# Attention scores of four heads in one run, summed over the rotation's two parts in PSUM, and a mean square by products with a column of ones

## The chip, the cores and the metric

One core of a Trainium2 chip runs the whole kernel in one launch. The metric is device time in microseconds (us). The engines are TensorE (PE in the profile; PEld is its weight load), VectorE (DVE), ScalarE (ACT), GpSimd (POOL) and SyncE (SP, which only issues transfers).

## The reference

`x` is 128 batches of 128 tokens of 128 numbers, `adj` a 128x128 matrix per batch. There are two residual layers, each on a layernorm of `x`:

```
x = x + gnn(layernorm(x), adj)        agg = eps*h + adj @ h
                                      h1 = agg @ W1 + b1                      (512 wide)
                                      out = silu(h1 * rsqrt(mean(h1^2) + 1e-6) * rms_weight) @ W2 + b2
x = x + ffn(layernorm(x))             hn = rmsnorm(x) * ln1_w
                                      q = hn @ wq.T  (4 heads of 32),  k, v = hn @ wk.T, hn @ wv.T  (2 heads of 32)
                                      q = q*cos + rotate_half(q)*sin;  k = k*cos + rotate_half(k)*sin
                                      scores = q @ k.T / sqrt(32), causal;  y = softmax(scores) @ v
                                      x = x + y @ wo.T
                                      flat = rmsnorm(x) * ln2_w;  the best two of 8 experts by a router
                                      x = x + sum of gate * (silu(flat @ w1.T) * (flat @ w3.T)) @ w2.T
```

Everything is float32.

## The kernel before

**Two stages.** In the first, 32 groups of four batches (512 tokens, `COLS`) go through GNN, attention and router, and each token's row is scattered in DRAM to the lists of its two experts. In the second, 272 tiles of 128 rows go through the experts, whose results are added to the output by indirect transfers. The change lies in the first stage.

**The pipeline of the first stage.** `pipelined` (L226) gives each engine a fixed list of steps for one turn of a loop, and each step has a letter for the group it works on: Z is the group after the turn's, A the turn's own (GNN), B the one before (normalisation, q, k, v, scores, maxima), C two before (softmax, attention, output projection), D three before (router, ranks, scatter). Each engine does its list strictly in order; semaphores are the only link between engines. No planner moves anything: the order within a turn is what the lists (L438 GpSimd, L580 ScalarE, L879 VectorE, L1168 TensorE) say. The turns from 4 to 30 are a hardware loop; the ones around it are written out.

**VectorE's list** in a turn: copies of transposed probabilities (L797), the normalised rows of B, the product with the Gram matrix (`gram_product`, L687), statistics of Z, `ms_out` (L690), `yT_out`, `ropes_k` (L757), `choose` (routing of D), `ropes_q` (L770), `x2_out` (L740), slots and gates of D, scaling of GNN chunks 0 and 1 (L706), maxima of two heads (L784), scaling of chunks 2 and 3, maxima of the other two heads, layernorm of Z, the first residual sum of A.

**TensorE's list**: aggregation, transposes of probabilities, the Gram product, transposes, attention (`attend`, L1113, four heads in four column groups of 32), `rsum_turn`, `mean_square` (L1016), transposes of D, `keys` (L1066), `router` (L1143), `queries_values`, `project`, `ranks`, `spread`, GNN chunks 0 and 1 (`hidden_1`, L1041), `scores_1` (heads 0 and 1), chunks 2 and 3 (`hidden_2`, L1046), `scores_2` (heads 2 and 3), the second GNN product (`gnn_out`, L1052).

**The mean square.** The mean square of the 512 hidden values is taken from the 128-wide aggregate by a Gram matrix: `agg_gram` holds, with the feature on the partition and 512 tokens along the row, terms whose sum over the features is wanted for each token. TensorE transposes it into the PSUM bank `pa[2]` (four 128x128 transposes), VectorE sums each token's 128 terms (L693) and clamps and shifts the sums (L697). GpSimd takes the power -1/2, ScalarE widens it, TensorE spreads it into columns, and VectorE multiplies chunks 0 to 3 with it.

**The rotation.** `queries_values` makes q and its rotated half in two PSUM banks. `ropes_q` multiplies them by cos and sin into `rope_q[:, 0]` and `rope_q[:, 1]` and adds the two into `qT` (L778). `ropes_k` does the same for the keys, in one product for both parts, and writes each key head to the row groups of its two query heads in `kT`.

**The scores.** For each head the causal mask is laid into the head's own bank `pb[1 + h]` by a bf16 product with the identity (L1086), and four products (one per batch, 32 rows of `qT` against 32 rows of `kT`, in the row group of the head) add to it (L1090). Each of these float32 products is issued as two passes. `s_psum` counts two runs per group, and the maxima of two heads wait for each.

**Around it.** In `hidden_1` the second chunk's product waits for x2 of group C (`x2_done`), because it overwrites the bank that x2 is read from. ScalarE's list after x2 is: squares of x2 (L554), the layernorm rows of B (L541), the four SiLUs of A (L500). `gnn_out` waits for all four. GpSimd sends eight scatters per turn (L434) when slots and gates are done, then takes the power for B's normalised rows (L403).

Of the kernel before, what the change touches and what calls it, by code (L numbers as in the profile page):

```python
# [8 lines left out]
ALU = mybir.AluOpType  # L9
ACT = mybir.ActivationFunctionType  # L10
X_AXIS = mybir.AxisListType.X

BATCHES, TOKENS, DIM = 128, 128, 128
PER_GROUP = 4
GROUPS = BATCHES // PER_GROUP
COLS = PER_GROUP * TOKENS
GNN_HID = 512
GNN_CHUNKS = GNN_HID // 128
HEADS, KV_HEADS, HEAD_DIM = 4, 2, 32
# [39 lines left out]
def gnn_attention_moe(nc, t):  # L59
    ctx = ExitStack()  # L60
    with ctx:
        def sb(name, shape, dt=F32):
            return ctx.enter_context(nc.sbuf_tensor(name, shape, dt))

        def bank(name):
            return ctx.enter_context(nc.psum_tensor(name, [128, COLS], F32))

        def sem(name):
            return ctx.enter_context(nc.semaphore(name))


        def packed(name):

            sizes = [int(np.prod(shape)) for _, shape in PACKS[name]]
            tile = sb(f"{name}_pack", [128, sum(sizes)])
            views, at = [], 0
            for (_, shape), size in zip(PACKS[name], sizes):
                view = tile[:, at:at + size]
                views.append(view.rearrange("p (a b) -> p a b", a=shape[0]) if len(shape) == 2 else view)
                at += size  # L80
            return tile, views
# [7 lines left out]
        ones = sb("ones", [128, 128])  # L89
# [6 lines left out]
        ms_base = sb("ms_base", [128, 1])  # L96
        ms_least = sb("ms_least", [128, 1])
# [22 lines left out]
        ln1 = sb("ln1", [128, PER_GROUP, DIM])  # L120
        agg = sb("agg", [128, COLS])
        agg_gram = sb("agg_gram", [128, COLS])
        ms_sum = sb("ms_sum", [128, PER_GROUP])
        ms = sb("ms", [128, PER_GROUP])
        rrms = sb("rrms", [128, PER_GROUP])
        rrms_wide = sb("rrms_wide", [128, PER_GROUP, 128])
# [13 lines left out]
        hnT = sb("hnT", [128, COLS])  # L140
        rope_k = sb("rope_k", [128, COLS])
        rope_q = sb("rope_q", [128, 2, COLS])
        qT = sb("qT", [128, COLS])
        kT = sb("kT", [128, COLS])
        v = sb("v", [128, PER_GROUP, KV_HEADS, HEAD_DIM])
        neg_max = sb("neg_max", [128, HEADS, PER_GROUP])
# [54 lines left out]
        pa = [bank(f"pa{i}") for i in range(3)]  # L201
        pb = [bank(f"pb{i}") for i in range(5)]
# [3 lines left out]
        def S(name):  # L206

            if name not in sems:
                sems[name] = sem(name)
            return sems[name]  # L210
# [415 lines left out]
        def _(dve):  # L626
# [34 lines left out]
            def per_batch(ap):  # L661
                return ap.unsqueeze(1).to_broadcast([128, PER_GROUP, 128])
# [27 lines left out]
            def ms_out(a):  # L690
                dve.wait_ge(S("ms_psum"), a + 1)
                dve.wait_ge(S("ms_done"), a)
                dve.tensor_reduce(ms_sum[:], pa[2][:].rearrange("p (b c) -> p b c", b=PER_GROUP), X_AXIS, ALU.add  # L693
                                  ).then_inc(S("ms_sum_done"), 1)
                dve.wait_ge(S("ms_sum_done"), a + 1)

                dve.tensor_scalar(ms[:], ms_sum[:], ms_least[:, 0:1], ms_base[:, 0:1], ALU.max, ALU.add  # L697
                                  ).then_inc(S("ms_done"), 1)

            def scale_hid(a, lo, hi):  # L700
# [56 lines left out]
            def ropes_k(b):  # L757


                dve.wait_ge(S("qk_psum"), 3 * b + 1)  # L760
                dve.tensor_tensor(rope_k[:].rearrange("p (b t) -> p b t", b=4),
                                  pb[1][:].rearrange("p (b t) -> p b t", b=4), per_batch(cos_sin[:]), ALU.mult
                                  ).then_inc(S("rope_done"), 1)
                dve.wait_ge(S("rope_done"), 3 * b + 1)
                dve.wait_ge(S("s_psum"), 2 * b)
                for part in (slice(0, 64), slice(64, 128)):
                    last = dve.tensor_tensor(kT[part, :], rope_k[0:64, :], rope_k[64:128, :], ALU.add)
                last.then_inc(S("qk_done"), 1)

            def ropes_q(b):  # L770
                for n in range(2):
                    dve.wait_ge(S("qk_psum"), 3 * b + n + 2)
                    dve.tensor_tensor(rope_q[:, n, :].rearrange("p (b t) -> p b t", b=4),
                                      pb[3 + n][:].rearrange("p (b t) -> p b t", b=4), per_batch((cos, sin)[n][:]),
                                      ALU.mult).then_inc(S("rope_done"), 1)
                dve.wait_ge(S("rope_done"), 3 * b + 3)
                dve.wait_ge(S("s_psum"), 2 * b)
                dve.tensor_tensor(qT[:], rope_q[:, 0, :], rope_q[:, 1, :], ALU.add).then_inc(S("qk_done"), 1)  # L778

            def maxes(b, heads):  # L780
                for h in heads:
                    dve.wait_ge(S("s_psum"), 2 * b + 1 + h // 2)
                    dve.wait_ge(S("probs_done"), 4 * b)
                    dve.tensor_reduce(neg_max[:, h, :], pb[1 + h][:].rearrange("p (b s) -> p b s", b=4), X_AXIS,  # L784
                                      ALU.max, negate=True).then_inc(S("max_done"), 1)

            def maxes_1(b):
                maxes(b, range(2))

            def maxes_2(b):  # L790
                maxes(b, range(2, HEADS))
# [70 lines left out]
            def slots(d):  # L862
# [15 lines left out]

            pipelined(dve, [("C", probsT_out_1), ("B", norm_2), ("C", probsT_out_2), ("A", gram_product),  # L879
                            ("Z", stats_1), ("A", ms_out), ("C", yT_out), ("B", ropes_k), ("D", choose),  # L880
                            ("B", ropes_q), ("C", x2_out), ("D", slots), ("D", gates), ("A", scale_hid_1),
                            ("B", maxes_1), ("A", scale_hid_2), ("B", maxes_2), ("Z", norm_1), ("A", x1_out)],
                      once={0: gram_weights, 1: routing_tables})
# [90 lines left out]
        def _(pe):  # L974
# [4 lines left out]
            def cols(n):  # L979
                return slice(n * 128, (n + 1) * 128)  # L980
# [35 lines left out]
            def mean_square(a):  # L1016
                pe.wait_ge(S("gram_product_done"), a + 1)
                for n in range(PER_GROUP):
                    last = pe.transpose(pa[2][:, cols(n)], agg_gram[:, cols(n)], ident[:])
                last.then_inc(S("ms_psum"), 1)  # L1020

            def spread(a, d):
# [56 lines left out]
                    last = pe.matmul(pb[0][:, 64 * n:64 * n + 64], hnT[:, cols(n)], wv[:], start=True, stop=True)  # L1079
                last.then_inc(S("v_psum"), 1)  # L1080

            def scores(b, half):
                pe.wait_ge(S("qk_done"), 2 * b + 2)
                heads = range(2 * half, 2 * half + 2)
                for h in heads:
                    pe.matmul(pb[1 + h][:], ident_bf[:], mask_rows[:], start=True, stop=False)  # L1086
                for n in range(PER_GROUP):
                    for h in heads:
                        part = slice(32 * h, 32 * h + 32)
                        last = pe.matmul(pb[1 + h][:, cols(n)], qT[part, cols(n)], kT[part, cols(n)], start=False,  # L1090
                                         stop=(n == 3))
                last.then_inc(S("s_psum"), 1)

            def scores_1(b):
                scores(b, 0)

            def scores_2(b):
                scores(b, 1)

            def probs_turn(c, heads):  # L1100
                for h in heads:
# [51 lines left out]
            def ranks(d, b):  # L1153
# [7 lines left out]
                for n in range(PER_GROUP + 1):  # L1161
                    out = pb[0][:, LISTS * n:LISTS * (n + 1)]
                    terms = [(ones_bf, of[m]) for m in range(n)] + [(before_bf, of[n]) for _ in range(n < PER_GROUP)]
                    for m, (rows_of, ones_of) in enumerate(terms):
                        last = pe.matmul(out, rows_of[:], ones_of, start=(m == 0), stop=(m == len(terms) - 1))
                last.then_inc(S("rank_psum"), 1)

            pipelined(pe, [("A", aggregate), ("C", probs_turn_1), ("A", gram_aggregate), ("C", probs_turn_2),  # L1168
                           ("Bc", hn_turn), ("Cd", attend), ("Ca", rsum_turn), ("A", mean_square), ("D", flat_turn),
                           ("B", keys), ("Da", router), ("Bc", queries_values), ("C", project), ("Db", ranks),  # L1170
                           ("Ad", spread), ("Ac", hidden_1), ("B", scores_1), ("A", hidden_2), ("B", scores_2),
                           ("A", gnn_out)], once={0: gram_weights, 1: other_weights})


# [169 lines left out]
```

## Time and profile before

| | |
|---|---|
| median of 3 runs | 1595.0 us (1594.84 to 1595.97) |
| the profiled execution, its own time | 1595.88 us |
| its span in the trace | 1594.2 us |
| mean granted TensorE clock over the span | 0.976 |
| busy: TensorE, VectorE, ScalarE, GpSimd | 89%, 66%, 61%, 63% of the span |

The span is the time from the first to the last instruction of the profiled execution. Busy shares over the whole span mix the two stages and say little about either. In a timeline each line is an instruction or a merged run of like ones (x16 is sixteen of them), with its start and length in us; what stands in brackets is how long the engine had been idle before it and what released it.

### The profile page before, as it was taken

What the parts mean: (1) busy time and instruction counts of PE and PEld (TensorE: products, weight loads), DVE (VectorE), ACT (ScalarE), POOL (GpSimd) and SP (SyncE); (2) the same over time, 40 slices, a digit from 0 to 9 for tenths busy, and PEclk for the clock granted to TensorE, in tenths of its full rate; (3) what the DMA queues carried; (4) which work ended last, traced back from release to release, by engine and by line L of the source; (5) the groups of instructions that cost most, each with busy time, mean ns of one, the idle gap of its engine ahead of it and who ended that gap; (6) DMA issues with size and microseconds to landing.
All of it is one profiled execution on the core that took longest, in us unless ns stands there. A gap on an engine that the chain in (4) does not pass through costs nothing. (4 is left out here: it accounts for less than half of the span.)

```text
span 1594.2 us, 41531 instructions
## 1 busy us (share of the span) xinstructions
PE 1422.2 (89%) x10168; PEld 1062.1 (67%) x10169; DVE 1058.4 (66%) x3523; ACT 969.2 (61%) x3138; POOL 1010.4 (63%) x1002
## 2 busy tenths in 40 slices
PE   6988888888888888888888728999999999999997
PEld 4665656566665656656565526888888888888885
DVE  5898898989898898988988633444444444444442
ACT  1767667676766767676676615555555555555553
POOL 2366666666665666666665546666666766666765
PEclk9999999999999999999999858999999999999998
DMA  2611111111111111111110113444444444444443
GB/s 89 217 41 56 45 51 48 46 47 40 58 42 48 45 51 49 40 55 45 51 49 21 35 49 68 58 60 57 60 59 58 61 58 60 59 58 58 59 60 39
DMA packets 125409, 89.67 MB, mean 56 GB/s; under 512 B 18752, under 2 KB 112064, under 8 KB 124992
## 3 DMA queue, kind: packets, MB, share of 16 engines
q0 software_dynamic: 47872, 35.70, 16.1%
q1 hardware_dynamic: 76064, 52.40, 11.6%
q10 hardware_dynamic: 1440, 1.19, 0.2%
q8 instruction: 13, 0.21, 0.1%
q14 instruction: 20, 0.16, 0.0%
HBM read 41.46 MB, written 47.78 MB: 56 GB/s over the span
## 5 line engine op out<-in xcount | busy, mean ns | idle before, releaser
L457 POOL DMA_INDIRECT out<-expert_out,token x272 | 422.4, 1553 | 197.5 <-issue 134.1
L434 POOL DMA_INDIRECT sorted<-rows,slot x256 | 247.9, 968 | 190.9 <-DVE rows L858 120.4
L940 DVE TENSOR_TENSOR probsT<-pb,probsT 128x341 f32<-128x341 f32 x272 | 139.5, 513 | 223.0 <-ACT probsT L616 182.6
L616 ACT ACTIVATE probsT<-pb 128x341 f32<-128x341 f32 x272 | 124.0, 456 | 195.9 <-PE pb L1194 195.9
L1194 PE MATMUL pb<-w1e,tokT 128*128 x544 | 204.1, 456 | 1.3 <-ACT tokT L598 1.2
L1198 PE MATMUL pb<-w3e,tokT 128*128 x544 | 200.9, 451 | 0.0
L519 ACT ACTIVATE probs<-pb,neg_max 128x128 f32<-128x128 f32 x512 | 182.2, 405 | 0.4
L607 ACT COPY hhT<-pa 128x256 f32<-128x256 f32 (+1 forms) x544 | 145.1, 319 | 20.4 <-PE pa L1222 1.1
L1052 PE MATMUL pa<-gnn_pack,hid 128*128 128x128 f32 x1024 | 122.8, 279 | 22.4 <-ACT hid L500 22.3
L1198 PEld LDWEIGHTS pb<-w3e,tokT 128*128 128x128 f32 x544 | 103.2, 190 | 53.3 <-issue 0.5
L1052 PEld LDWEIGHTS pa<-gnn_pack,hid 128*128 128x128 f32 x1024 | 116.7, 192 | 29.1 <-ACT hid L500 29.1
L1222 PE MATMUL pa<-early_pack,probsT 128*128 128x128 f32 (+1 forms) x816 | 133.6, 273 | 0.0
L1222 PEld LDWEIGHTS pa<-early_pack,probsT 128*128 128x128 f32 (+1 forms) x816 | 101.3, 146 | 39.8 <-issue 1.4
L519 ACT ACTIVATION_READ_ACCUMULATOR probs<-pb,neg_max 128x1 f32 x512 | 125.4, 245 | 0.0
L1206 PE MATMUL pa<-w2e,hhT 128*128 (+1 forms) x816 | 113.5, 275 | 0.0
L1206 PE MATMUL pb<-w2e,hhT 128*128 (+1 forms) x816 | 113.4, 275 | 0.0
L598 ACT COPY tokT<-pa 128x128 f32<-128x128 f32 x272 | 72.1, 265 | 62.6 <-PE pa L1215 58.1
L1041 PE MATMUL pa<-agg,gnn_pack 128*128 128x512 f32 x128 | 70.0, 632 | 44.4 <-DVE x L745 44.4
L388 POOL TENSOR_TENSOR rrms<-ms,minus_half 128x4 f32<-128x4 f32 x32 | 32.5, 1017 | 113.5 <-DVE ms L697 113.5
L1206 PEld LDWEIGHTS pa<-w2e,hhT 128*128 128x128 f32 (+1 forms) x816 | 101.8, 192 | 0.2 <-issue 0.2
L1206 PEld LDWEIGHTS pb<-w2e,hhT 128*128 128x128 f32 (+1 forms) x816 | 101.8, 192 | 0.0
L950 DVE TENSOR_SCALAR expert_out<-pb,tile_in 128x128 f32<-128x128 f32 x136 | 47.7, 351 | 76.6 <-PE pb L1206 76.6
(192 smaller groups left out, 3137.8 us busy)
## 6 DMA issues: line engine op xcount, KB each, us to landing
tile_in<-sorted SPq DMA_DIRECT2D x272, 66.0 KB, 2.0
xs<-in_x SPq DMA_DIRECT2D x32, 256.0 KB, 2.6
adj_in<-in_adj SPq DMA_DIRECT2D x32, 256.0 KB, 2.8
out<-xs SPq DMA_DIRECT2D x32, 256.0 KB, 2.3
out<-expert_out,token POOLq DMA_INDIRECT x272, 3.3
sorted<-rows,slot POOLq DMA_INDIRECT x256, 2.3
out<-zero_rows SPq DMA_DIRECT2D x1, 2048.0 KB, 20.9
w2e<-in_w2e SPq DMA_DIRECT2D x1, 1536.0 KB, 15.3
```

Source lines behind the costliest of these rows:

```text
L434: pool.indirect_dma_start(t["sorted"][:], bass.IndirectOffsetOnAxis(ap=slot[:, n, k:k + 1], axis=0), rows[:, n, :], None).then_inc(scatter ...
L457: pool.indirect_dma_start(t["out"][:], bass.IndirectOffsetOnAxis(ap=token[:, u:u + 1], axis=0), expert_out[:, u, :], None, compute_op=ALU. ...
L519: last = act.activation(probs[:, h, n * 128:(n + 1) * 128], pb[1 + h][:, n * 128:(n + 1) * 128], ACT.Exp, bias=neg_max[:, h, n:n + 1], acc ...
L598: act.copy(tokT[:, u % 2, :], pa[0][:, 0:128]).then_inc(S("tokT_done"), 1)
L607: last = act.copy(hhT[0:m, u % 2, parts, :], pa[1][0:m, 128 * parts.start:128 * parts.stop].rearrange("p (c n) -> p c n", n=128))
L616: act.activation(act_g[:, u % 2, :], pb[u % 2][:, 0:HID], ACT.Silu).then_inc(S("g_done"), 1)
L940: dve.tensor_tensor(hh[:, u % 2, :], pb[2 + u % 2][:, 0:HID], act_g[:, u % 2, :], ALU.mult).then_inc(S("hh_done"), 1)
L1052: last = pe.matmul(pa[n // 2][:, cols(n % 2)], hid[:, c, cols(n)], w2g[:, c, :], start=(c == 0), stop=(c == GNN_CHUNKS - 1))
L1194: pe.matmul(pb[u % 2][:, 0:HID], tokT[:, u % 2, :], w1e[:, bass.ds(e, 1), :] .rearrange("p e n -> p (e n)"), start=True, stop=True).then_i ...
L1198: pe.matmul(pb[2 + u % 2][:, 0:HID], tokT[:, u % 2, :], w3e[:, bass.ds(e, 1), :] .rearrange("p e n -> p (e n)"), start=True, stop=True).th ...
L1206: last = pe.matmul((pb[4], pa[2])[u % 2][:, 0:DIM], hhT[0:m, u % 2, c, :], w2e[0:m, bass.ds(e, 1), c, :].rearrange("p e n -> p (e n)"), st ...
L1222: last = pe.transpose(pa[1][0:m, cols(c)], hh[:, u % 2, lo:lo + m], ident[:])
```

## The change

The sum over the rotation's two parts is no longer made by VectorE: `qT` is gone, and the scores take the products of both `rope_q[:, 0]` and `rope_q[:, 1]` with `kT` and add them in PSUM. The two runs of scores become one run of all four heads, ahead of `hidden_2`; both pairs of maxima wait for it. `s_psum` now counts once per group, and two intermediate semaphore counts go. In the mean square, TensorE multiplies each batch's 128 columns of `agg_gram` with a column of ones, so that four columns of `pa[2]` hold the sums, and VectorE's reduction goes.

```diff
             def ms_out(a):
                 dve.wait_ge(S("ms_psum"), a + 1)
                 dve.wait_ge(S("ms_done"), a)
-                dve.tensor_reduce(ms_sum[:], pa[2][:].rearrange("p (b c) -> p b c", b=PER_GROUP), X_AXIS, ALU.add
-                                  ).then_inc(S("ms_sum_done"), 1)
-                dve.wait_ge(S("ms_sum_done"), a + 1)
-
-                dve.tensor_scalar(ms[:], ms_sum[:], ms_least[:, 0:1], ms_base[:, 0:1], ALU.max, ALU.add
+                dve.tensor_scalar(ms[:], pa[2][:, 0:PER_GROUP], ms_least[:, 0:1], ms_base[:, 0:1], ALU.max, ALU.add
                                   ).then_inc(S("ms_done"), 1)
...
-                dve.wait_ge(S("rope_done"), 3 * b + 1)
-                dve.wait_ge(S("s_psum"), 2 * b)
+                dve.wait_ge(S("rope_done"), b + 1)
+                dve.wait_ge(S("s_psum"), b)
...
             def ropes_q(b):
+                dve.wait_ge(S("s_psum"), b)
                 for n in range(2):
                     dve.wait_ge(S("qk_psum"), 3 * b + n + 2)
-                    dve.tensor_tensor(rope_q[:, n, :].rearrange("p (b t) -> p b t", b=4),
-                                      pb[3 + n][:].rearrange("p (b t) -> p b t", b=4), per_batch((cos, sin)[n][:]),
-                                      ALU.mult).then_inc(S("rope_done"), 1)
-                dve.wait_ge(S("rope_done"), 3 * b + 3)
-                dve.wait_ge(S("s_psum"), 2 * b)
-                dve.tensor_tensor(qT[:], rope_q[:, 0, :], rope_q[:, 1, :], ALU.add).then_inc(S("qk_done"), 1)
+                    last = dve.tensor_tensor(rope_q[:, n, :].rearrange("p (b t) -> p b t", b=4),
+                                             pb[3 + n][:].rearrange("p (b t) -> p b t", b=4),
+                                             per_batch((cos, sin)[n][:]), ALU.mult)
+                last.then_inc(S("qk_done"), 1)
...
                 for h in heads:
-                    dve.wait_ge(S("s_psum"), 2 * b + 1 + h // 2)
+                    dve.wait_ge(S("s_psum"), b + 1)
...
             def mean_square(a):
                 pe.wait_ge(S("gram_product_done"), a + 1)
                 for n in range(PER_GROUP):
-                    last = pe.transpose(pa[2][:, cols(n)], agg_gram[:, cols(n)], ident[:])
+                    last = pe.matmul(pa[2][:, n:n + 1], agg_gram[:, cols(n)], ones[:, 0:1], start=True, stop=True)
...
-            def scores(b, half):
+            def scores(b):
                 pe.wait_ge(S("qk_done"), 2 * b + 2)
-                heads = range(2 * half, 2 * half + 2)
-                for h in heads:
+                for h in range(HEADS):
                     pe.matmul(pb[1 + h][:], ident_bf[:], mask_rows[:], start=True, stop=False)
                 for n in range(PER_GROUP):
-                    for h in heads:
-                        part = slice(32 * h, 32 * h + 32)
-                        last = pe.matmul(pb[1 + h][:, cols(n)], qT[part, cols(n)], kT[part, cols(n)], start=False,
-                                         stop=(n == 3))
+                    for r in range(2):
+                        for h in range(HEADS):
+                            part = slice(32 * h, 32 * h + 32)
+                            last = pe.matmul(pb[1 + h][:, cols(n)], rope_q[part, r, cols(n)], kT[part, cols(n)],
+                                             start=False, stop=(n == 3 and r == 1))
                 last.then_inc(S("s_psum"), 1)
...
-                           ("Ad", spread), ("Ac", hidden_1), ("B", scores_1), ("A", hidden_2), ("B", scores_2),
+                           ("Ad", spread), ("Ac", hidden_1), ("B", scores), ("A", hidden_2),
                            ("A", gnn_out)], once={0: gram_weights, 1: other_weights})
```

## Rows read from the trace of the kernel before

**Rows 1.** The page: its first line.

```profile
span 1594.2 us, 41531 instructions
```

**Rows 2.** Windows by stretch; columns: from:to, length, busy us (instructions) by engine, PEclk, DMA share, GB/s

```profile
200.00:300.00 100.00, 87.65 (x716) 62.41 (x715) 89.47 (x300) 71.68 (x238) 65.19 (x78) 1.00 0.15 50
...
900.00:950.00 50.00, 19.54 (x150) 14.87 (x148) 15.98 (x85) 15.56 (x68) 22.19 (x28) 0.56 0.10 34
```

**Rows 3.** Waits from 200 to 700 us: who for whom, us in total, times, longest

```profile
PEld pa L1041 <- DVE x L745: 42.8, 18, 2.4
```

**Rows 4.** Timeline of VectorE, one turn; columns: start us, length us, engine, line, operation

```profile
411.54 1.29 DVE L797 COPY probsT<-pb 128x512 f32<-128x512 f32 x2 [0.34 <-issue]
...
417.32 0.69 DVE L693 TENSOR_REDUCE ms_sum<-pa 128x4 f32<-128x512 f32 x1
...
418.05 0.29 DVE L697 TENSOR_SCALAR ms<-ms_sum,ms_least,ms_base 128x4 f32<-128x4 f32 x1
...
418.85 0.68 DVE L761 TENSOR_TENSOR rope_k<-pb,attention_pack 128x512 f32<-128x512 f32 x1
...
424.07 1.68 DVE L778 TENSOR_TENSOR qT<-rope_q 128x512 f32<-128x512 f32 x1
...
425.67 0.68 DVE L745 TENSOR_TENSOR x<-pa,ln 128x512 f32<-128x512 f32 x1
...
429.42 1.28 DVE L784 TENSOR_REDUCE neg_max<-pb 128x4 f32<-128x512 f32 x2
...
430.62 1.40 DVE L706 SCALAR_TENSOR_TENSOR hid<-pa,early_pack,rrms_cols 128x512 f32<-128x512 f32 x2
...
432.54 1.29 DVE L784 TENSOR_REDUCE neg_max<-pb 128x4 f32<-128x512 f32 x2 [0.52 <-PE pb L1090]
...
439.26 1.29 DVE L797 COPY probsT<-pb 128x512 f32<-128x512 f32 x2 [0.34 <-issue]
```

**Rows 5.** Timeline of ScalarE, same turn

```profile
426.38 0.31 ACT L554 ACTIVATE x_sq<-x 128x128 f32<-128x128 f32 x1 [1.82 <-DVE x L745]
...
430.57 2.56 ACT L500 ACTIVATE hid<-hid,gnn_pack 128x512 f32<-128x512 f32 x4
```

**Rows 6.** Timeline of TensorE, same turn

```profile
416.68 0.60 PE L1019 MATMUL pa<-early_pack,agg_gram 128*128 128x128 f32 x4
...
417.56 1.02 PE L1068 MATMUL pb<-hnT,wk 128*128 128x512 f32 x2
...
418.49 1.03 PE L1150 MATMUL pa<-attention_pack,flT 128*128 128x8 f32 x8
...
426.41 1.13 PE L1041 MATMUL pa<-agg,gnn_pack 128*128 128x512 f32 x2 [1.60 <-DVE x L745]
...
427.37 0.60 PE L1086 MATMUL pb<-mask_rows,ident_bf 128*128 128x512 bf16 x2
...
427.89 1.16 PE L1090 MATMUL pb<-kT,qT 32*128 32x128 f32 x16
...
428.98 1.99 PE L1046 MATMUL pa<-agg,gnn_pack 128*128 128x512 f32 x4
...
433.18 3.84 PE L1052 MATMUL pa<-gnn_pack,hid 128*128 128x128 f32 x32 [0.69 <-ACT hid L500]
```

**Rows 7.** Windows of 1 us, instructions of L1090 and then of L1122 alone

```profile
427.85:428.85 1.00, 0.96 (x16) 0.96 (x16) 1.00 0.15 53
...
414.85:415.85 1.00, 0.96 (x32) 0.82 (x32) 1.00 0.00 0
```

**Rows 8.** Timeline of GpSimd, the reciprocal root behind the scatters

```profile
438.94 1.04 POOL L403 TENSOR_TENSOR rstd<-var,minus_half 128x4 f32<-128x4 f32 x1 [0.19 <-DVE var L736]
```

**Rows 9.** One late turn: timelines of GpSimd and TensorE, then a window

```profile
487.36 0.98 POOL L434 DMA_INDIRECT sorted<-rows,slot  x1 [2.03 <-issue]
...
498.54 0.65 PE L1063 MATMUL pb<-early_pack,hn 128*128 128x128 f32 x4 [1.78 <-DVE hn L753]
...
500.00:503.40 3.40, 3.40 (x32) 2.96 (x25) 2.56 (x12) 1.65 (x5) 0.00 (x0) 0.50 0.25 77
```

More of the change, by code:

```diff
@@ L122, in gnn_attention_moe @@
         agg_gram = sb("agg_gram", [128, COLS])
-        ms_sum = sb("ms_sum", [128, PER_GROUP])
         ms = sb("ms", [128, PER_GROUP])
@@ L142, in gnn_attention_moe @@
         rope_q = sb("rope_q", [128, 2, COLS])
-        qT = sb("qT", [128, COLS])
         kT = sb("kT", [128, COLS])
@@ L1080, in queries_values @@
                 last.then_inc(S("v_psum"), 1)
-            def scores(b, half):
+            def scores(b):
                 pe.wait_ge(S("qk_done"), 2 * b + 2)
-                heads = range(2 * half, 2 * half + 2)
-                for h in heads:
+                for h in range(HEADS):
                     pe.matmul(pb[1 + h][:], ident_bf[:], mask_rows[:], start=True, stop=False)
                 for n in range(PER_GROUP):
-                    for h in heads:
-                        part = slice(32 * h, 32 * h + 32)
-                        last = pe.matmul(pb[1 + h][:, cols(n)], qT[part, cols(n)], kT[part, cols(n)], start=False,
-                                         stop=(n == 3))
+                    for r in range(2):
[3 more added lines that the diff above has]
+                                             start=False, stop=(n == 3 and r == 1))
                 last.then_inc(S("s_psum"), 1)
[L1094 to L1098, printed above, removed]
             def probs_turn(c, heads):
```

## The prediction

> **What bounds the kernel now.** I read the windows by stretch first, to find the stage. Up to about 900 us the groups run through the pipeline: 89.5 of 100 us of VectorE and 87.7 of TensorE are busy, so two engines are close to full and neither is quite. After it come the experts [rows 2], which the change doesn't touch. The question is therefore the length of one turn of the group loop. Two successive starts of the copy at L797 are 411.54 and 439.26 [rows 4]: a turn takes 27.72 us.
>
> Next, what ends last inside a turn. The list of waits gives one large entry for TensorE: it waits for x2 of L745 in each turn, 42.8 us over 18 turns [rows 3]. The timelines show why this is the loop. VectorE works without a gap worth counting from 411.54 to x2 at 425.67 [rows 4]. From x2 the thread goes to ScalarE, which had waited 1.82 us for it, starts at 426.38 and is then busy through the four SiLUs, which end at 430.57 + 2.56 = 433.13 [rows 5]. The second GNN product starts at 433.18, having waited 0.69 for the SiLUs [rows 6], and its sum brings VectorE to the next turn at 439.26. So **the turn is VectorE up to x2, then ScalarE, then TensorE, then VectorE again**. VectorE's other work after x2 (scaling, maxima) has a little slack: it waits 0.52 for scores at 432.54 [rows 4]. A microsecond taken from VectorE ahead of x2 counts, until something else is late there.
>
> **The change part by part.**
>
> *The sum of the rotation's two parts (L778) goes.* It starts at 424.07 and x2 at 425.67 [rows 4]: 1.60 us of VectorE, directly ahead of x2. The wait between rotation and sum goes with it, at most a few hundredths.
>
> *The reduction of the mean square (L693) goes.* From its start at 417.32 to that of L697 at 418.05 are 0.73 us [rows 4]. But TensorE now makes products with a column of ones in place of transposes. Four transposes take 0.60 (L1019) [rows 6]; the nearest row for the products is the router's, eight passes of 128x8 in 1.03 (L1150) [rows 6], since an fp32 product is issued as two passes. So TensorE takes 0.43 more. VectorE's next step then starts at 417.32 + 0.43 = 417.75 and reads PSUM directly. I keep L697's 0.29 for it: the reduction ahead of it reads PSUM with 128 times the elements in only 0.69, and 0 to 0.1 more would vanish in the next wait. The rotation of k (L761) followed L697's start by 0.80, so VectorE would be there at 418.55 instead of 418.85. It can't start then: it needs the keys, whose product starts at 417.56 and takes 1.02 [rows 6], and which are moved by the same 0.43 to 419.01. With a semaphore's 0.05 the rotation starts at 419.06, **0.21 later than now**. So this half alone gains nothing on the path and costs 0.2; its 0.73 is hidden behind TensorE. (Bounds: 0.73 gained if the products were as short as the transposes, 0.43 lost if VectorE had been waiting already.)
>
> *Together up to x2:* 425.67 - 1.60 + 0.21 = 424.28, and x2 is done at 424.96. What is late next? TensorE. It stood idle from 424.81 (426.41 less the 1.60 of its wait), and is now 0.43 later, so it gets to the second product of L1041 at about 425.2; x2 is there, and the wait of [rows 3] is gone. I take 425.15, since rows that follow without a wait start some 0.07 ahead of the modelled end of the one before.
>
> *The scores in one run.* TensorE's steps were: two mask products, 427.37 to 427.89 (0.52); sixteen passes until L1046 starts at 428.98 (1.09); L1046; then the same again for the other two heads. Now four masks and 64 passes stand in front of L1046. The masks start at 425.15 + 0.96 = 426.11 and, with two more at about 0.215, take 0.95. The 64 passes are twice as many as before (two parts of the rotation), and what they cost depends on how many row groups the array works at once. The trace has both kinds of row: sixteen passes of two heads (32 rows each) are busy 0.96 us; 32 passes of four heads (32 columns each) are busy the same 0.96 [rows 7]. So the passes go side by side, one per group, at 0.112 per set. Four row groups aren't in this trace. The ends: sets of four at 0.112, 16 x 0.112 = 1.79, or sets of two, 32 x 0.112 = 3.58. I take 1.79, because the loops are written as in the attention products, heads innermost, each head has rows and a PSUM bank of its own, and rows and columns agree where both are shown.
>
> From the first pass at 427.06 the run is eight sets longer than the old one: 8 x 0.112 = 0.90. So L1046 starts at 427.06 + 1.09 + 0.90 = 429.05, and the maxima can start at 427.06 + 1.16 + 0.05 + 0.90 = 429.17. That is in fact earlier than now (429.42 [rows 4]), though VectorE, ahead by 1.4 us, must wait about a microsecond there: **a new wait takes most of what x2 gained**.
>
> *From there.* Two maxima take 1.20 (429.42 to 430.62), so scaling of chunk 2 starts at 430.37. Chunk 3's product ends with L1046 at 429.05 + 1.99 = 431.04, just as scaling of chunk 2 ends, and its scaling is done at 430.37 + 1.40 = 431.77. The last SiLU (2.56 / 4 = 0.64) ends at 432.44 and L1052 starts at 432.49 instead of 433.18 [rows 6]: **0.69 us per turn**. ScalarE's own list could have been ready 1.4 us earlier, so it waits here too.
>
> *What else moves.* GpSimd: the scatters start 1.4 earlier, and the root behind them waited 0.19 for VectorE already [rows 8], so it has room. No DMA is added, and none moves against another on its queue: loads wait for the same steps, in the same order. ScalarE's router copies come 0.4 later with TensorE's shift, ahead of VectorE's need by more than that. The two maxima of the second half need no scores any more: 0.52 of wait goes, but it lay beside ScalarE's work.
>
> **Sum.** 32 turns carry scores: 32 x 0.69 = 22 us. The profiled execution took 1595.9 us (span 1594.2 [rows 1]); the median of the runs is 1595.0, so 0.9 lower. 1595.0 - 22 is 1573; with the first and last turns, where fewer stages compete and the 1.6 may count in full, I say **1572**.
>
> **Rivals.**
>
> *A. The row groups go two at a time (slower).* The place is the run of 64 passes. If four heads advance at the pace of two, the run is 1.79 longer, everything behind it too, and a turn gains 0.69 - 1.79 = -1.10: 35 us, 1630. It decides from 0.69 / 16 = 0.043 more per set on (0.155 in place of 0.112). For it: the trace shows only two row groups at once. Against: four column groups [rows 7]. Chance 0.12.
>
> *B. Four row groups overlap, but not fully.* A quarter of the way to A is 0.45 a turn: 0.24 left, 8 us, 1587. Chance 0.10. The Trainium skill's page "TensorE: Matmul & The Clock Gate", Part 3, reports 3.07 times instead of 4 for four row groups of K = 32; by that, as an estimate, the gain would be 5 us and the time 1590. The trace shows no such loss for columns.
>
> *C. The clock falls more often.* In one turn the second scatter was issued after 2.03 us of waiting, TensorE then waited 1.78 for the normalised rows, and the granted clock fell to half, 1.2 GHz, from 500.00 to 503.40 [rows 9]. At half speed such a stretch costs up to 1.7 us. After the change TensorE waits some 1.4 us ahead of L1052 (431.04 to 432.49), and spends 0.43 more on single-column products. One fall in every third turn would be 10 x 1.7 = 17 us: 1589. Against it: waits of 1.60 in every turn now [rows 6] leave the clock at 1.00 from 200 to 300 [rows 2]. Chance 0.07.
>
> *D. More is kept.* If VectorE's order hid the score run (shorter masks, overlap I don't see), up to the whole 1.39 of x2 could count: 32 x 1.39 = 44 us, 1551. Chance 0.04.
>
> **How the numbers follow.** The forecast has 0.67, within 1563 to 1581 (0.45 to 1.0 a turn: 0.2 from the keys, 0.25 from sets at up to 0.127). The range runs from 1558 to 1592; it leaves out A and most of D, and the outer parts of B and C, about 0.2 in all. About 0.2%, 3 us, is what a measurement of this kernel can tell from no change. Faster: the forecast, D, and most of B and C, 0.83. Same: the far parts of B and C, 0.04. Slower: A, and 0.01 of C, 0.13.
>
> **What would show it.** Right: the turn near 27.0; L1041 without its wait for x2; a single run of 64 passes of L1090's kind, busy near 2.0 us, with the maxima waiting about a microsecond for it; the rotation of k waiting for the keys. A busy time near 3.8 for that run means A and overturns the forecast; between 2.2 and 2.8 means B. More stretches at half clock before 900 us mean C. If the k rotation starts no later than now, my 0.21 was wrong, and the gain should be larger by about as much if TensorE follows.

## The result and the profile after

| | before | after |
|---|---|---|
| median | 1595.3 us (4 runs, 1594.84 to 1595.97) | 1637.0 us (4 runs, 1634.92 to 1639.47) |
| ratio | | 1.0261, 95% interval 1.0244 to 1.0279 |
| span of the profiled execution | 1594.2 us | 1635.3 us |
| mean granted clock | 0.976 | 0.971 |
| one turn of the group loop | 27.72 us | 28.91 us |

The change made the kernel 41.6 us slower, where 23 us of gain were forecast. The turn is 1.19 us longer; 32 turns carry scores, which is 38 us and nearly all of it.

First, VectorE's timeline of one turn of the changed kernel. It answers to [rows 4]; the columns are the same.

```profile
431.71 1.29 DVE L790 COPY probsT<-pb 128x512 f32<-128x512 f32 x2 [0.35 <-issue]
...
437.83 0.28 DVE L691 TENSOR_SCALAR ms<-pa,ms_least,ms_base 128x4 f32<-128x4 f32 x1 [0.28 <-PE pa L1012]
...
439.18 0.69 DVE L755 TENSOR_TENSOR rope_k<-pb,attention_pack 128x512 f32<-128x512 f32 x1 [0.47 <-PE pb L1061]
...
442.58 1.18 DVE L828 CAST order<-order 128x8 f32<-128x8 uint32 x1
443.80 1.31 DVE L832 TENSOR_TENSOR chosen<-routing_pack,order 128x32 bf16<-128x32 f32 x2
445.03 1.27 DVE L768 TENSOR_TENSOR rope_q<-pb,attention_pack 128x512 f32<-128x512 f32 x2
446.23 0.67 DVE L739 TENSOR_TENSOR x<-pa,ln 128x512 f32<-128x512 f32 x1
...
451.11 1.29 DVE L777 TENSOR_REDUCE neg_max<-pb 128x4 f32<-128x512 f32 x2 [1.05 <-PE pb L1083]
...
460.61 1.29 DVE L790 COPY probsT<-pb 128x512 f32<-128x512 f32 x2 [0.34 <-issue]
```

Several things are as forecast: the scaled mean square waits for TensorE (0.28), the rotation of k waits for the keys (0.47), the sum qT is gone, the maxima wait about a microsecond (1.05). What is new carries no bracket at all: a cast of 128x8 numbers takes 1.18 us, and two comparisons of 128x32 take 1.31. Nothing waits there by the profile; the instructions are simply long. In the kernel before, the same two lines of the turn of [rows 4] are these:

```profile
422.34 0.17 DVE L835 CAST order<-order 128x8 f32<-128x8 uint32 x1
422.55 0.29 DVE L839 TENSOR_TENSOR chosen<-routing_pack,order 128x32 bf16<-128x32 f32 x2
```

The two lines took 0.46 us and take 2.49: **2.03 us more, on the path to x2**. Next, what ran beside them. GpSimd's timeline of the kernel before, same turn:

```profile
422.65 1.33 POOL L382 TENSOR_TENSOR xs<-xs,gnn_pack 128x512 f32 x1
423.93 1.27 POOL L364 TENSOR_TENSOR adj_eps<-adj_in,eps_ident 128x512 f32<-128x512 f32 x1
```

and GpSimd's timeline of the kernel after, in the turn shown above:

```profile
438.19 1.02 POOL L386 TENSOR_TENSOR rrms<-ms,minus_half 128x4 f32<-128x4 f32 x1 [2.84 <-DVE ms L691]
...
442.47 1.27 POOL L380 TENSOR_TENSOR xs<-xs,gnn_pack 128x512 f32 x1
443.70 1.26 POOL L362 TENSOR_TENSOR adj_eps<-adj_in,eps_ident 128x512 f32<-128x512 f32 x1
```

These are GpSimd's two large additions, `add_b2` (L380, L382 before) and `add_epsilon` (L362, L364 before). Set the ends side by side. After: the first addition ends at 442.47 + 1.27 = 443.74 and the cast at 443.76; the second ends at 444.96, the comparisons at 445.11. Before: cast and first comparison began at 422.34 and 422.55, ahead of the first addition (422.65), and the second comparison within 0.02 us of it; none was held. But the sum qT, whose 1.68 is in [rows 4], began at 424.07 under the second addition, which ended at 425.20; qT ended at 425.75, 0.55 later. So in either kernel such a VectorE instruction, with its operands in SBUF and begun under a large GpSimd addition, ends only after it. Before, one of these was held in this stretch of the turn; after, two are.

What moved them: counted from the start of the turn's copies, the first addition begins at 442.47 - 431.71 = 10.76 instead of 11.11, because the mean square comes earlier (6.12 instead of 6.51 for L697 of [rows 4]) and GpSimd's list hangs on it; the cast begins at 10.87 instead of 10.80, because the k rotation waits for the keys. The cast was 0.31 ahead of the addition and is now 0.11 behind it.

Last, TensorE's timeline of the changed kernel (answers to [rows 6]):

```profile
445.17 0.18 PE L1152 MATMUL pb<-chosen,before_bf 128*128 128x16 bf16 x1 [1.55 <-DVE chosen L832]
...
446.00 2.08 PE L1034 MATMUL pa<-agg,gnn_pack 128*128 128x512 f32 x4
447.92 1.03 PE L1078 MATMUL pb<-mask_rows,ident_bf 128*128 128x512 bf16 x4
448.88 2.07 PE L1083 MATMUL pb<-kT,rope_q 32*128 32x128 f32 x64
450.87 1.98 PE L1039 MATMUL pa<-agg,gnn_pack 128*128 128x512 f32 x4
454.52 3.84 PE L1045 MATMUL pa<-gnn_pack,hid 128*128 128x128 f32 x32 [1.67 <-ACT hid L498]
```

TensorE now waits 1.55 us for the comparisons ahead of the ranks. The wait for x2 of [rows 6] is gone, as forecast: the first chunks go in one line x4. And the run of 64 passes takes 1.99 us from its first to the next instruction, which is the forecast's four row groups at once.

### The profile page after: what moved, and what is told of

It is laid out like the page before. It is cut to its first block and busy times, and to the rows that moved or that the text cites. A ratio compares the mean times of both kernels' runs of the same rounds, so it can differ in the third digit from the quotient of the medians.

```text
span 1635.3 us, 43690 instructions
## 1 busy us (share of the span) xinstructions
PE 1438.3 (88%) x11320; PEld 1077.2 (66%) x11321; DVE 1043.4 (64%) x3459; ACT 977.3 (60%) x3138; POOL 1010.5 (62%) x1002
## 3 DMA queue, kind: packets, MB, share of 16 engines
q10 hardware_dynamic: 1440, 1.19, 0.2%
## 5 line engine op out<-in xcount | busy, mean ns | idle before, releaser
L777 DVE TENSOR_REDUCE neg_max<-pb 128x4 f32<-128x512 f32 x128 | 82.1, 683 | 42.6 <-PE pb L1083 42.6
L498 ACT ACTIVATE hid<-hid,gnn_pack 128x512 f32<-128x512 f32 x128 | 87.2, 718 | 34.6 <-DVE hid L700 34.0
L700 DVE SCALAR_TENSOR_TENSOR hid<-pa,early_pack,rrms_cols 128x512 f32<-128x512 f32 x128 | 90.9, 745 | 10.3 <-PE pa L1034 7.4
```

The costliest lines, as they stand in the source:

```text
L700: dve.scalar_tensor_tensor(hid[:, c, :], pa[c % 2][:], b1g[:, c:c + 1], rrms_cols[:], ALU.add, ALU.mult).then_inc(S("scaled_done"), 1)
```

## The experiments

Two theories. **P**: the two GpSimd additions hold up VectorE's SBUF instructions in `choose`, about 1.0 us each, and all else went as forecast. **S**: the one long run of scores and the common wait on it cost the time, and the long cast is a by-product off the path. "Turn" is the median interval between successive starts of x2's addition. All ratios are to the kernel before on the same chip (medians 1594.4 to 1595.6), with their 95% interval.

**Half alone: scores.** The change with the mean square put back:

```diff
-                dve.tensor_scalar(ms[:], pa[2][:, 0:PER_GROUP], ms_least[:, 0:1], ms_base[:, 0:1], ALU.max, ALU.add
+                dve.tensor_reduce(ms_sum[:], pa[2][:].rearrange("p (b c) -> p b c", b=PER_GROUP), X_AXIS, ALU.add
...
+                dve.tensor_scalar(ms[:], ms_sum[:], ms_least[:, 0:1], ms_base[:, 0:1], ALU.max, ALU.add
...
-                    last = pe.matmul(pa[2][:, n:n + 1], agg_gram[:, cols(n)], ones[:, 0:1], start=True, stop=True)
+                    last = pe.transpose(pa[2][:, cols(n)], agg_gram[:, cols(n)], ident[:])
```

> The scores' half of the change alone; the mean square is as before. Theory P (VectorE's cast and comparisons in the routing step are held up while GpSimd runs its two large additions, because the shorter mean square moved GpSimd's list ahead by about 0.4 us and the later keys moved VectorE's routing back by 0.2): GpSimd stays where it was, so the cast takes 0.17 and the two comparisons 0.3 us; x2 is 1.6 us earlier, the score run decides, turn 26.7 us, total about 1561 us (1553 to 1570). Theory S (the one long run of scores and the wait of both pairs of maxima behind it cost the time): as slow as the changed kernel, turn 28.9 us, total about 1630 to 1637 us.

Measured: 1565.5 us, ratio 0.9821 (0.9808 to 0.9835), turn 26.71. VectorE's timeline of this kernel, and then GpSimd's:

```profile
411.31 0.17 DVE L833 CAST order<-order 128x8 f32<-128x8 uint32 x1
411.52 0.30 DVE L837 TENSOR_TENSOR chosen<-routing_pack,order 128x32 bf16<-128x32 f32 x2
```

```profile
411.63 1.33 POOL L381 TENSOR_TENSOR xs<-xs,gnn_pack 128x512 f32 x1
412.91 1.27 POOL L363 TENSOR_TENSOR adj_eps<-adj_in,eps_ident 128x512 f32<-128x512 f32 x1
```

The cast begins 0.32 ahead of the addition again and is short. The long run of scores is all there, and the kernel is 29 us faster than before: S falls.

**Half alone: mean square.** The kernel before with only `ms_out` and `mean_square` changed, as in the change's diff.

> The mean square's half alone; scores as before. Theory P: cast and comparisons lose 2.0 us to GpSimd, the keys 0.2, the sum of the rotation's parts falls from 1.68 to 0.69 us since GpSimd is done by then: turn 27.72 + 1.26 = 29.0 us, total about 1635 us (1622 to 1642). Theory S: no more than the later keys, about 0.2 us a turn, total 1595 to 1603 us.

Measured: 1632.1 us, ratio 1.0237 (1.0221 to 1.0253), turn 28.94 to 29.1. VectorE's timeline of this kernel:

```profile
440.35 1.18 DVE L830 CAST order<-order 128x8 f32<-128x8 uint32 x1
441.57 1.31 DVE L834 TENSOR_TENSOR chosen<-routing_pack,order 128x32 bf16<-128x32 f32 x2
...
444.11 0.69 DVE L773 TENSOR_TENSOR qT<-rope_q 128x512 f32<-128x512 f32 x1
```

This half has all of the slowdown. See the last line too: with both additions over by then, qT takes 0.69, not the 1.68 of [rows 4]. Its own price is 0.69; the other microsecond was the wait for `add_epsilon`. So the halves don't add up: alone, the scores half takes 1.01 us from a turn; on top of this half it takes hardly anything (28.91 against 28.94 to 29.1).

**The change with the first addition held back** until the comparisons are done:

```diff
-            def add_b2(a):
+            def add_b2(a, d):
+                if d is not None:
+                    pool.wait_ge(S("chosen_done"), d + 1)
...
-                             ("B", ratio_2), ("A", add_b2), ("Z", add_epsilon), ("D", scatter), ("A", rstd_2),
+                             ("B", ratio_2), ("Ad", add_b2), ("Z", add_epsilon), ("D", scatter), ("A", rstd_2),
```

> The changed kernel with one wait more: GpSimd's first large addition waits until VectorE's comparisons are done. Theory P: cast 0.17, comparisons 0.3 us, turn 26.9 to 27.0 us, total about 1573 us (1565 to 1581). Theory S: nothing changes or a little slower, about 1637 us.

Measured: 1577.4 us, ratio 0.9897 (0.9882 to 0.9912), turn 26.99. VectorE's timeline of this kernel:

```profile
414.92 0.17 DVE L830 CAST order<-order 128x8 f32<-128x8 uint32 x1
415.13 0.29 DVE L834 TENSOR_TENSOR chosen<-routing_pack,order 128x32 bf16<-128x32 f32 x2
```

and the addition in GpSimd's:

```profile
415.68 1.28 POOL L382 TENSOR_TENSOR xs<-xs,gnn_pack 128x512 f32 x1 [0.83 <-DVE chosen L834]
```

One wait on GpSimd, 0.83 us long, takes 60 us from the changed kernel. The additions now lie beside the q rotations and x2, which take 1.28 and 0.68 as ever; those have one operand in PSUM. The hold-up has not vanished, it has moved behind x2, to a product of the ranks with the choices that took 0.22 in the kernel before:

```profile
417.39 0.88 DVE L864 TENSOR_TENSOR rank<-rank,chosen 128x64 f32<-128x64 f32 x1
...
421.52 1.29 DVE L779 TENSOR_REDUCE neg_max<-pb 128x4 f32<-128x512 f32 x2 [0.48 <-PE pb L1085]
```

There VectorE still waits 0.48 for the scores afterwards, so this hold-up lies in time that was idle.

**The same without a wait: small additions.** This kernel adds b2 to one column of each batch and epsilon to one column of the adjacency, and leaves the other adjacency columns at zero.

```diff
+            pool.memset(adj_eps[:], 0.0)
...
+                pool.tensor_tensor(adj_eps[:, :, 0:1], adj_in[:, :, 0:1],
+                                   eps_ident[:, 0:1].unsqueeze(1).to_broadcast([128, PER_GROUP, 1]), ALU.add)
...
+                pool.tensor_tensor(x1[:, :, 0:1], x1[:, :, 0:1],
+                                   b2g[:, 0:1].unsqueeze(1).to_broadcast([128, PER_GROUP, 1]), ALU.add)
```

> The changed kernel with GpSimd's two large additions cut to one column per batch: the adjacency's epsilon is added to one column and the other columns of the operand stay zero, and b2 is added to one column. Theory P: cast 0.17, comparisons 0.3 us, turn 27.0 us or a little less, total 1565 to 1578 us. Theory S: turn 28.9 us, total about 1637 us.

Measured (one run): 1575.2 us, turn 26.98. The additions take 0.20 each, the cast 0.17, though it begins 0.12 behind the first addition as in the changed kernel. It is their length that does it, not their order among the semaphores.

**The kernel before with its own hold-up removed.** Here `add_epsilon` waits until the last sum of the rotation, qT, is done:

```diff
-            def add_epsilon(z):
+            def add_epsilon(z, b):
...
+                if b is not None:
+                    pool.wait_ge(S("qk_done"), 2 * b + 2)
```

> The kernel before with one wait more: GpSimd's second large addition (epsilon on the adjacency) waits until VectorE has made the sum of the rotation's parts. Theory P: that sum takes 0.69 instead of 1.68 us, since 1.0 of it was waiting for GpSimd; the turn is shorter by 0.3 to 0.9 us (the scatters, started late by the wait, may limit it), total 1567 to 1587 us. Theory S, or 1.68 us as the sum's own time: no gain, 1593 to 1600 us.

Measured: 1577.0 us, ratio 0.9887 (0.9871 to 0.9902), turn 27.04. Nothing of the change is in it, and its turn is as short as the one forecast for the change (27.03); the time falls by 17.6 us. The two timelines, VectorE's

```profile
445.43 0.69 DVE L780 TENSOR_TENSOR qT<-rope_q 128x512 f32<-128x512 f32 x1
```

and GpSimd's

```profile
446.20 1.27 POOL L366 TENSOR_TENSOR adj_eps<-adj_in,eps_ident 128x512 f32<-128x512 f32 x1 [0.87 <-DVE qT L780]
```

show qT at its own 0.69 again.

**The wait by itself**: the wait of `add_b2` in the kernel with the scores half, which has no collision there.

> The scores' half alone, with GpSimd's first large addition waiting for VectorE's comparisons. Theory P: those were free of GpSimd already in the scores' half alone, so nothing changes: turn 26.7 us, total 1562 to 1569 us; the later product of ranks and choices may be held up some 0.3 us longer, beside other work. If the wait itself were what helped in the changed kernel (whatever it waits for), it would gain here too: 1550 us or less.

Measured: 1564.3 us, ratio 0.9809 (0.9794 to 0.9824), turn 26.69 against 26.71. The wait does nothing where there is nothing to part ahead of x2. It does hold the product of ranks and choices 0.88 instead of 0.49, and the turn is no longer for it.

**Another hold-up of the same kind.** The copy that widens the sums (`rsum_wide`) takes about 1.00 us in the kernels so far (1.18 where `add_epsilon` waits for qT); it begins under GpSimd's residual addition (`sums_out`). In the kernel with the scores half, that addition is put behind it:

```diff
-            def sums_out(d):
+            def sums_out(d, c):
+                if c is not None:
+                    pool.wait_ge(S("rsum_wide_done"), c + 1)
...
-            pipelined(pool, [("D", tokens_step), ("D", sums_out), ("A", rrms_1), ("Z", rstd_1),
+            pipelined(pool, [("D", tokens_step), ("Dc", sums_out), ("A", rrms_1), ("Z", rstd_1),
```

> The scores' half alone, with GpSimd's other large addition (x1 + x2) waiting until VectorE has widened the reciprocals. Theory P: that copy, 1.00 us now and ending 0.28 us after GpSimd's addition, falls to 0.3 to 0.5 us; TensorE had 0.22 us of waiting at that place, so the turn gains about 0.2 us: total about 1559 us (1555 to 1563). If 1.00 us is the copy's own time: no change, 1565 us.

Measured: 1584.6 us, ratio 0.9938 (0.9925 to 0.9952), turn 27.47. A miss of 25 us. The timeline of VectorE in this kernel tells why:

```profile
438.91 0.41 DVE L809 COPY rsum_wide<-rsum 128x512 f32<-128x512 f32 x1
...
446.59 1.36 DVE L839 TENSOR_TENSOR chosen<-routing_pack,order 128x32 bf16<-128x32 f32 x2
```

with GpSimd's:

```profile
446.61 1.30 POOL L383 TENSOR_TENSOR xs<-xs,gnn_pack 128x512 f32 x1
```

The copy did fall to 0.41, as expected. But everything behind it moved, and now the second comparison begins under `add_b2`, which began at 446.61 and ended at 447.91; the comparisons end at 447.95. I had made the mistake of the prediction once more: removed one hold-up and not asked what the shift would bring under another.

**Both waits**: that kernel with `add_b2` behind the comparisons as well.

> The scores' half alone with both waits: GpSimd's x1 + x2 waits for the widened reciprocals, and its first addition behind the power for VectorE's comparisons. Theory P: the copy takes 0.41 us, and the comparisons, which the first wait alone had pushed under GpSimd (1.36 instead of 0.30 us), are free again: turn 26.4 us, total about 1555 us (1552 to 1561). Theory S says nothing of it; if the 27.5 us of the first wait alone had another cause than the comparisons, it stays above 1575 us.

Measured: **1553.4 us, ratio 0.9750 (0.9736 to 0.9763)**, turn 26.40, the best of the runs and faster than both kernels. Over 200 to 700 us the groups of VectorE's instructions by line are (columns: count, then busy us and mean ns of one, then idle before it):

```profile
L811 DVE COPY rsum_wide<-rsum 128x512 f32<-128x512 f32 x19 | 7.8, 409 | 0.0
L841 DVE TENSOR_TENSOR chosen<-routing_pack,order 128x32 bf16<-128x32 f32 x38 | 5.6, 189 | 0.7
L837 DVE CAST order<-order 128x8 f32<-128x8 uint32 x19 | 3.2, 171 | 0.7
```

Each is at its shortest in every turn. The product of ranks and choices is held here too, behind x2 (0.88).

**Both waits in the full change:**

> The whole change with both waits, so that neither copy, cast nor comparisons meet GpSimd's additions; against the scores' half with both waits (26.40 us a turn, 1553 us) it shows what the mean square's half is worth by itself. Theory P with the keys as the limit: the longer products delay the keys, 0.2 to 0.3 us a turn lost, turn 26.6 to 26.8 us, total 1561 to 1570 us. If the mean square's half gains once nothing collides: 1550 us or less.

Measured: 1565.1 us, ratio 0.9806 (0.9790 to 0.9822), turn 26.71. Against 26.40 this is what the mean-square half costs when nothing ahead of x2 is held up: 0.31 us a turn. In this kernel VectorE waits 0.58 for the products with ones and 0.48 for the keys behind them.

**One run of scores or two.** The kernel with the scores half, its scores again in two runs of two heads, each summed over both parts in PSUM:

```diff
-            def scores(b):
+            def scores(b, half):
...
+                heads = range(2 * half, 2 * half + 2)
...
-                           ("Ad", spread), ("Ac", hidden_1), ("B", scores), ("A", hidden_2),
+                           ("Ad", spread), ("Ac", hidden_1), ("B", scores_1), ("A", hidden_2), ("B", scores_2),
```

> The scores' half alone, but in two runs of two heads as before (both parts of the rotation, 32 passes a run, the mean square as before). If two row groups advance at 0.112 us per pair of passes, as in the trace of before, the two runs take 1.8 us more of TensorE than the one run of four heads, most of it beside ScalarE's work: turn 27.1 us, total about 1578 us (1570 to 1588). If the single run is a loss in itself (theory S), this is the faster form: below 1560 us.

Measured: 1573.5 us, ratio 0.9868 (0.9852 to 0.9883), turn 27.02. TensorE's timeline of this kernel:

```profile
420.29 2.05 PE L1089 MATMUL pb<-kT,rope_q 32*128 32x128 f32 x32
...
424.62 2.05 PE L1089 MATMUL pb<-kT,rope_q 32*128 32x128 f32 x32
```

32 passes over two row groups take 2.05 each time; 64 over four take 2.07 above. That is four at once without loss. The one run is worth 0.31 a turn. And as two runs the scores half gains no more than the plain wait on the kernel before (27.04): taking the sum's own 0.69 from VectorE, with twice the passes on TensorE, bought nothing there.

**GpSimd slowed by useless work.** If only the place of `add_b2` counts, anything ahead of it does. The changed kernel, with three useless 128x4 products in front of the addition:

```diff
+        spare = sb("spare", [128, 3, PER_GROUP])
...
+                for n in range(3):
+                    pool.tensor_tensor(spare[:, n, :], minus_half[:], minus_half[:], ALU.mult)
```

> The changed kernel with three useless products of 128x4 numbers more on GpSimd, 0.2 us each, ahead of its first large addition. Theory P: the additions start 0.6 us later, behind cast and comparisons, which fall to 0.17 and 0.3 us: the added work makes the turn shorter, 27.0 us, total 1571 to 1581 us. Theory S, or if the wait for the comparisons itself had helped and not the later start: 1637 us or more.

Measured: 1603.4 us, ratio 1.0055 (1.0040 to 1.0070), turn 28.03. A miss in size. VectorE's timeline

```profile
429.23 0.17 DVE L831 CAST order<-order 128x8 f32<-128x8 uint32 x1
429.44 1.44 DVE L835 TENSOR_TENSOR chosen<-routing_pack,order 128x32 bf16<-128x32 f32 x2
```

and GpSimd's

```profile
429.12 0.50 POOL L381 TENSOR_TENSOR spare<-minus_half 128x4 f32<-128x4 f32 x3
429.57 1.26 POOL L383 TENSOR_TENSOR xs<-xs,gnn_pack 128x512 f32 x1
```

show that the three took 0.50, less than I had counted: they moved the addition by 0.45, past the cast and the first comparison and not past the second. With six of them instead of three:

> The changed kernel with six useless products of 128x4 numbers on GpSimd, 0.15 us each as the three took, so that its additions start 0.9 us later instead of 0.45. Theory P: both comparisons come through as well as the cast, the second 1.0 us goes: turn 27.0 us, total 1572 to 1582 us. If later additions only push the collision on to another instruction ahead of x2, it stays near 1603 us.

Measured: 1575.8 us, ratio 0.9880 (0.9861 to 0.9899), turn 27.00; the cast takes 0.17 and both comparisons 0.36. So two, one and no hold-ups give turns of 28.91, 28.03 and 27.00. Work that does nothing made the changed kernel 61 us faster, which no theory of the scores explains.

## Why the prediction was wrong, step by step

The forecast's turn set beside the runs; all times count from the start of the turn's copies, and the forecast's come from its text less 411.54. The third column is the changed kernel, the fourth the same with the wait of `add_b2`:

| start of | forecast | after | after, `add_b2` held back |
|---|---|---|---|
| rotation of k | 7.52 | 7.47 | 7.48 |
| x2 | 12.74 | 14.52 | 12.51 |
| 64 passes | 15.52 | 17.17 | 15.26 |
| chunks 2 and 3 | 17.51 | 19.16 | 17.25 |
| maxima | 17.63 | 19.40 | 17.49 |
| second GNN product | 20.95 | 22.81 | 20.90 |
| next turn | 27.03 | 28.90 | 26.98 |

Up to the k rotation the forecast holds, and from the 64 passes on the kernel after is 1.65 to 1.87 behind it at each step. What lies between is `choose`.

- **The step that failed: "GpSimd: ... so it has room", under "What else moves".** It asked whether GpSimd would be late for anyone. It was not late but early, and that was the harm: its additions moved 0.35 ahead, the cast 0.07 back, and 2.03 us of hold-up came onto VectorE's path. The half that "gains nothing on the path and costs 0.2" cost 2.4% by itself.
- **The qT sum, "1.60 us of VectorE".** As a price it was mis-sized: its own time is 0.69, and the rest was the wait for `add_epsilon`. The 1.60 did leave the path where the additions meet nothing else (26.99), but the additions are still there and hold whatever comes under them next (there the product of ranks and choices, 0.88). The sign was at hand: the sum at 1.68 with both operands in SBUF, x2 of the same size with one in PSUM at 0.68; and in 6 of the 32 turns before, the sum itself had taken 0.69 (five at the ends of the loop and one near 512 us).
- **The mean square.** Forecast 0.21 later with bounds of 0.73 gained and 0.43 lost. Without hold-ups it costs 0.31 a turn: inside the bounds. With them it is far outside, as the bounds held only TensorE's and VectorE's own durations.
- **Four row groups at once, 16 sets of 0.112.** Right: 1.99 from the first pass to the next instruction, forecast 1.99. One reading on the way was wrong: the 0.96 that the forecast took for both kinds of pass is what the windows of [rows 7] cut out, as both begin 0.04 ahead of a run and end before it does. The whole runs take 1.16 and 1.08 for eight sets each, so the step of 0.112 stood all the same. **Rival A**, which gave 1630, comes near the measured time by another cause and is refuted: its sign was a run busy near 3.8.
- **Rival B** does not show: 64 passes over four row groups take 2.07, 32 over two take 2.05. So nothing is lost from two groups to four. The Trainium skill's page "TensorE: Matmul & The Clock Gate", Part 3, gives 3.07 times for four row groups of K = 32 at 512 columns. The passes here have 128 columns and none runs in one group alone, so the runs don't measure that figure itself; the longer run behind the forecast's estimate of 1590 did not come.
- **The clock, rival C.** More stretches at half clock did come: six of about 3.4 us in the group loop (near 94, 384, 415, 562, 852 and 883 us) against two in the kernel before (near 500, [rows 9], and 889). Five turns with one are 1.3 to 1.5 us longer than 28.91, some 7 us. From the first x2 to the last the trace has 895.4 us after and 857.0 before: 31 turns at 1.19 are 37 of these 38.5, the five turns add 7, and the turn near 500 (31.36 with its fall before, 29.69 after) and the last two turns give back some 6. Another 2.7 lie ahead of the first x2 and behind the last. As a cause C is small, and a hold-up costs as much without it: with the three useless products no stretch between 50 and 900 us is at half clock, and the turn is still 1.03 longer than with six. The windows by stretch show one:

```profile
415.50:418.70 3.20, 3.20 (x7) 1.50 (x6) 2.95 (x13) 2.53 (x11) 0.00 (x0) 0.50 0.49 164
```

- **The way back from x2 to the next turn** (maxima waiting, SiLUs 0.69 earlier): right in its times, by the table's last column. The wait at the maxima is 0.48 there and not about a microsecond, since the held product of ranks and choices lies in it. **Rival D** does not show: with `add_b2` held back the turn is 0.73 shorter than before, not 1.39.

## What to carry to other kernels

Before a duration is taken as the price of an instruction, compare the shortest and the usual duration of its group and of its like: a hold-up of this kind is busy time in the profile, with no bracket and no releaser. When a change moves work by a few tenths of a microsecond, lay the other engine's large SBUF instructions beside the new places, on the engine that comes earlier as much as on the one that comes later. And where two engines meet like this, a wait that fixes which goes first is worth more than luck: one took 60 us from the changed kernel and 18 from the kernel before. Both together took 12 from the scores half (1565.5 to 1553.4), while one of the two alone made it 19 slower. Such a wait moves the hold-up, so look where it goes.

## What the runs showed of the hardware

- Five kinds of VectorE instruction with all operands in SBUF, begun under a 128x512 GpSimd addition, end only after it (by 0.02 us the cast, by 0.55 the sum qT). Their durations grow so: the cast 0.17 to 1.18, one comparison 0.18 to 1.2, the sum of 128x512 0.69 to 1.68, the widening copy 0.41 to 1.00, the product of ranks and choices 0.22 to 0.88. Instructions with an operand in PSUM (q rotations, x2, copies of probabilities) keep their 0.63 to 0.69 beside the same additions. So do the statistics of `xs`, which read one tensor in SBUF: 0.27 each beside the residual addition in the kernel with both waits. The Trainium skill's page "SBUF — State Buffer", section "Who interferes with whom", says that VectorE and GpSimd share one pair of ports as an exclusive lock, that a VectorE instruction with two SBUF inputs, a copy or a cast can meet it, that one with at most one SBUF input outside the two-port modes doesn't, and that the order of issue decides who stands still. The durations here agree with that: the cast that began 0.31 ahead of the addition took 0.17, the one that began 0.11 behind it took 1.18. Much closer than that the starts don't tell: the second comparison began 0.01 behind the addition in the kernel before and took 0.18 (the addition 1.33 instead of 1.27), and 0.01 behind it with the three useless products and took 1.30. The cast's durations over the whole kernel after (count, then min, median and max in ns, then first and last start in us) are either short or held, and mostly held:

```profile
L828 DVE CAST order<-order x32: 171/1180/1185, 91.6 to 984.3; 128x8 f32<-128x8 uint32 x32
```

- The hold-up goes the other way too, and a long GpSimd instruction is not enough for it. GpSimd's power of 128x4 for `rstd` took 1.53 in the turn of [rows 4], where it began 0.03 behind VectorE's first sum of the keys, and 1.01 in the turn shown after, where it began 0.45 ahead of it. The sums of the keys (64x512, all in SBUF) took 0.69 each in either case, so beside a power of 1.01 us they were not held.

- The clock was at its half level, 1.2 GHz, from 415.50 to 418.70, in the window shown above. Just ahead of it, TensorE had waited 1.55 for the comparisons at 414.78; but it did so in other turns too, as at 445.17, without a fall. What tells the six stretches apart stays open.
